# Later sums of PE, the token sum inside gate and up, y ahead of the output weight, and rounding without a mask, in a linear attention and FFN layer

## The chip, the cores and the metric

The kernel runs on one core of a Trainium2 chip. The metric is the time on the device in microseconds (us). Each run gives one time; a profiled execution gives a trace of every engine besides. Engines: PE (TensorE, matmul), DVE (VectorE), ACT (ScalarE), POOL (GpSimd), SP (the queue that issues the transfers).

## The reference

One layer over x of 2 x 1024 tokens with 512 features, in float32. The weights of the FFN are rounded to float8 e4m3 before they are used.

```python
xn = layernorm(x)                                  # [2, 1024, 512]
Q, K, V = split(einsum('bsd,ed->bse', xn, W_in) + b_in)
Q, K = rope(Q, 256), rope(K, 256)
A = sum over tokens of (K / max(norm(K), 1e-12)) * V      # [2, 512]
s = einsum('bsd,ed->bse', A[:, None, :] * Q, W_out) + b_out + xn
gate = silu((xn @ fp8(gate_w)) * gate_scale)       # fp8: to e4m3 and back
up = (xn @ fp8(up_w)) * up_scale                   # 512 -> 1536
g = silu(((gate * up) @ fp8(down_w)) * down_scale) # 1536 -> 512
out = x + s * g
```

## The kernel before, in words

The 2048 tokens are worked on as NCH = 4 chunks of 512 tokens (TPC = 4 tiles of 128); two chunks are one batch. Activations are kept as a sum of two 16-bit halves (high and low), and so are the weights W_in and W_out, scaled by a power of two. One product of 128x128 by 512 columns is one matmul; a block takes 8 of them (gate, up), 12 (k, v, q, out) or 24 (down).

The order in chunk 0: norm and transposes, k and v for the 8 tiles of batch 0 (kv_first), gate and up for the 12 blocks of 128 hidden features (gate_up), 4 query blocks (queries), the token sum (sum_tokens), the down projection, the output projection. Chunk 1 has gate_up, queries, down and output; chunk 2 has k and v too.

Chunk 0 also prepares the weights, which arrive in 13 pieces of 1 MB through three buffers (raw). A piece is loaded when the one three places before it has been converted. A piece of gate_w, up_w or down_w has four blocks (n = 0 to 35 in all): ACT scales a block up by 2^20 into `magic` (bfloat16, scale_up), and DVE rounds two blocks at a time (quantise, indices shortened here):

```python
made[n] = done(dve.tensor_scalar(m, m, EXPONENT_16, HALF_BIT_16, ALU.bitwise_and, ALU.bitwise_or))
summed[n] = done(dve.scalar_tensor_tensor(msum, magic, MAGIC_MIN, raw, ALU.max, ALU.add))
dve.scalar_tensor_tensor(quantised, magic, MAGIC_MIN, msum, ALU.max, ALU.subtract)
```

Which blocks are rounded at which step is set by hand: ROUND_KV for the 8 tiles, ROUND_GU for the 12 gate/up blocks, ROUND_Q for 4 more steps. ACT runs two steps ahead (SCALE_LEAD). The steps 8 to 19 belong to gate/up blocks 0 to 11, the steps 20 to 23 follow gate_up on DVE, two blocks each.

The sums of squares of the weights give bounds for the scales. ACT squares a piece, DVE adds up (add_squares, `ssqp`), and PE adds over the partitions by a small matmul with ones (sum_partitions) into the bank `sums`; DVE takes the result (take_sums) and goes on with piece_scale or ffn_scale. The order of the sums is the list SUMS, and each waits until the one before it has been taken. In gate_up, PE issues sum_partitions behind the block that SUMS_AT names, and DVE issues add_squares behind the rounding of the block before the one that NORMS_AT names. ffn_scale(n) stands ahead of fuse block 4n, and piece_scale("q") and weight_low("q") follow fuse blocks 8, 9 and 10.

Block i of gate/up: PE fills a bank of ring_a (gate, 2 banks) and one of ring_b (up, 4 banks). ACT applies silu to the gate (L609), DVE multiplies by up (fuse_block, L941), ACT takes the high half (L615), and in chunk 0 POOL takes the low half (fuse_low, L519). silu of block i waits for fuse block i - 2, and gate block i waits for silu of block i - 2. Up block i waits until the bank has been read four places before.

A is the token sum: POOL adds the tiles (add_kv), PE sums over partitions with four small matmuls (sum_tokens, L1210), ACT copies the result to `asum`, DVE finds its largest value, PE sums that over partitions ("a0", "a1"), and DVE makes the scaled `asc` (scale_a). y = asc * q: y_high on ACT (L667), y_low on DVE (L1012), both ahead of output. POOL rotates two of the four query blocks first (rotate_q, L493 to L501). wo (the output weight) is split by weight_high("o") and weight_low("o") in the same stretch, and ACT scales `wd` in three parts (scale_down, L594), one for each of the three cuts of the down projection of chunk 0.

## Time and profile before

| | us |
|---|---|
| median of 3 runs (lowest, highest) | 491.47 (491.09, 491.49) |
| the profiled execution | 490.96 |
| its span | 489.4 |
| PE busy | 435.3 (89%) |
| DVE busy | 271.6 (56%) |
| POOL busy | 201.7 (41%) |
| ACT busy | 198.6 (41%) |

The span runs from the first to the last instruction of the profile; the profiled execution's own time is 1.6 us longer. Times of instructions below count from the start of the span. A row of the timeline gives start, duration, engine, line, operation, output<-inputs, count, and in brackets how long the engine stood idle before it and what ended that. "x2" is two instructions merged into one row. Two that follow one another overlap a little in their records, so that the distance between starts says what one costs.

### The profile page before, as it was taken

Reading aid. Unit: us, or ns where it says so; the run is one execution under the profiler, and the core shown is the slowest. Engines: PE = TensorE matmul, PEld = TensorE weight load, DVE = VectorE, ACT = ScalarE, POOL = GpSimd, SP = SyncE. Lnnn points to the kernel's source line nnn. Section 1 sums busy time; section 2 is a strip of 40 time slices with the busy share of each in tenths; the row PEclk is TensorE's granted clock in tenths of the full one; section 3 lists DMA queues with packets and bytes.
Section 4 is the critical chain, followed back from the end, with each engine's and each line's share of the span. In section 5 each row is a group of like instructions: output and inputs, shape, how many; then the busy total and the mean of one; then the engine's idle time right before and its main releaser. Section 6 shows DMA issues by size and latency. Waiting matters only on the chain.

```text
span 489.4 us, 5846 instructions
## 1 busy us (share of the span) xinstructions
PE 435.3 (89%) x2076; PEld 201.7 (41%) x2084; DVE 271.6 (56%) x476; ACT 198.6 (41%) x380; POOL 201.7 (41%) x272
## 2 busy tenths in 40 slices
PE   0599985295999879999999999999999999999996
PEld 0344432142444434444444444444444444444442
DVE  5799997978797465633133447534430453341416
ACT  3867546554577251454431012454111503333510
POOL 5069998231255053420551586220884430002700
PEclk9999999598999989999999999999999999999999
DMA  8940222162051016000000700000000031000002
GB/s 289 338 147 1 87 86 86 25 233 86 11 197 52 1 45 213 1 1 0 3 21 6 231 0 1 0 1 1 1 0 1 0 111 62 1 1 1 1 0 86
DMA packets 15389, 29.75 MB, mean 61 GB/s; under 512 B 1536, under 2 KB 1536, under 8 KB 15360
## 3 DMA queue, kind: packets, MB, share of 16 engines
q1 hardware_dynamic: 15360, 29.38, 18.1%
q8 instruction: 16, 0.26, 0.2%
q14 instruction: 13, 0.11, 0.1%
HBM read 25.18 MB, written 4.19 MB: 60 GB/s over the span
## 4 chain that ended last, share of the span: by engine, by line
PE 72%; DVE 2%; ACT 1%; issue 1%; ACTq 0%; DVEq 0%
PE ring_b L1143 30%; PE ring_a L1143 23%; PE ring_b L1199 9%; PE ring_b L1198 8%; PE turn L1118 1%; DVE kv_or_y L1012 1%; ACT fu_hi L615 1%; ACT xt_lo L557 0%; ACT xt_hi L556 0%; PE ring_a L1210 0%; PE sums L1138 0%; DVE gate_work L941 0%; DVE yy L1023 0%; ACT kv_or_y L667 0%; DVE yy L1027 0%
## 5 line engine op out<-in xcount | busy, mean ns | idle before, releaser
L609 ACT ACTIVATE gate_work<-ring_a,ngs 128x512 f32<-128x512 f32 x48 | 32.9, 686 | 108.7 <-PE ring_a L1143 108.7
L1143 PE MATMUL ring_a<-xt_hi,wg 128*128 128x512 f16 x192 | 74.7, 389 | 1.0 <-ACT gate_work L609 1.0
L1143 PE MATMUL ring_a<-xt_lo,wg 128*128 128x512 f16 x192 | 74.5, 388 | 0.0
L1199 PE MATMUL ring_b<-wd,fu_lo 128*128 128x512 bf16 x192 | 72.8, 379 | 0.5
L1143 PE MATMUL ring_b<-xt_hi,wu 128*128 128x512 f16 x192 | 72.8, 379 | 0.0
L1143 PE MATMUL ring_b<-xt_lo,wu 128*128 128x512 f16 x192 | 72.8, 379 | 0.0
L1198 PE MATMUL ring_b<-wd,fu_hi 128*128 128x512 bf16 x184 | 69.7, 379 | 0.0
L947 DVE TENSOR_TENSOR fu_lo<-gate_work,fu_hi 128x512 f16<-128x512 f32 x36 | 24.9, 692 | 68.1 <-ACT fu_hi L615 68.1
L1143 PE MATMUL ring_b<-wi_hi,xt_hi 128*128 128x512 f16 x128 | 49.0, 383 | 1.2 <-DVE kv_or_y L893 1.2
L1143 PE MATMUL ring_b<-wi_lo,xt_hi 128*128 128x512 f16 x128 | 49.0, 383 | 0.0
L1143 PE MATMUL ring_b<-wi_hi,xt_lo 128*128 128x512 f16 x128 | 49.0, 383 | 0.0
L1143 PE MATMUL ring_b<-wo_hi,kv_or_y 128*128 128x512 f16 x128 | 39.7, 387 | 5.6 <-DVE raw L979 5.6
L941 DVE SCALAR_TENSOR_TENSOR gate_work<-ring_b,nus,gate_work 128x512 f32<-128x512 f32 x48 | 35.7, 744 | 11.3 <-PE ring_b L1143 10.9
L615 ACT ACTIVATE fu_hi<-gate_work 128x512 f16<-128x512 f32 x48 | 29.8, 621 | 14.0 <-DVE gate_work L941 14.0
L601 ACT ACTIVATE kv_or_y<-kv_or_y 128x512 f32<-128x512 f32 x16 | 10.1, 630 | 61.3 <-DVE kv_or_y L884 61.3
L508 POOL TENSOR_TENSOR raw<-raw,bo_row 128x512 f32<-128x512 f32 x16 | 20.3, 1298 | 35.4 <-ACT raw L642 35.4
L493 POOL TENSOR_TENSOR gate_work<-x_in,cosf 128x512 f32<-128x512 f32 x4 | 6.5, 1623 | 68.4 <-ACT x_in L651 68.4
L519 POOL TENSOR_TENSOR fu_lo<-gate_work,fu_hi 128x512 f16<-128x512 f32 x12 | 15.5, 1290 | 39.6 <-ACT fu_hi L615 39.6
L867 DVE SCALAR_TENSOR_TENSOR msum<-yy,raw 128x512 f32<-128x512 bf16 x36 | 30.1, 876 | 0.0
L1143 PEld LDWEIGHTS ring_a<-xt_hi,wg 128*128 128x128 f16 x192 | 19.6, 102 | 23.7 <-issue 1.7
L513 POOL TENSOR_TENSOR yy<-yy,raw 128x512 f32<-128x512 f32 x12 | 15.2, 1263 | 32.7 <-DVE yy L1027 32.7
L1118 PE MATMUL turn<-ident,xn_hl 128*128 128x128 f16 x128 | 11.4, 241 | 19.4 <-ACT xt_lo L557 10.8
(129 smaller groups left out, 780.8 us busy)
## 6 DMA issues: line engine op xcount, KB each, us to landing
x_in<-x SPq DMA_DIRECT2D x16, 256.0 KB, 3.9
raw<-x SPq DMA_DIRECT2D x16, 256.0 KB, 2.8
out<-yy SPq DMA_DIRECT2D x16, 256.0 KB, 2.3
raw<-w_in_t SPq DMA_DIRECT2D x3, 1024.0 KB, 7.7
raw<-gate_w SPq DMA_DIRECT2D x3, 1024.0 KB, 5.8
raw<-up_w SPq DMA_DIRECT2D x3, 1024.0 KB, 5.2
raw<-down_w SPq DMA_DIRECT2D x3, 1024.0 KB, 5.3
raw<-w_out_t SPq DMA_DIRECT2D x1, 1024.0 KB, 5.3
```

Source lines behind the costliest of these rows:

```text
L508: pool.tensor_tensor(xb[:, t % TPC, :], xb[:, t % TPC, :], bo_row[:, :], ALU.add).then_inc(xb_ready, 1)
L513: pool.tensor_tensor(yy[:, t % 3, :], yy[:, t % 3, :], xf[:, t % TPC, :], ALU.add).then_inc(out_ready, 1)
L519: pool.tensor_tensor(fu_lo[:, i, :], fuse[:, n % 2, :], fu_hi[:, i, :], ALU.subtract)\
L609: nc.scalar.activation(silu_g[:, n % 2, :], ring_a[at_a("gate", j, i) % NA][:, :], ACT.Silu, scale=ngs[:, i:i + 1]).then_inc(silu_ready, 1)
L615: nc.scalar.activation(fu_hi[:, i, :], fuse[:, n % 2, :], ACT.Copy).then_inc(fu_hi_ready, 1)
L867: summed[n] = done(dve.scalar_tensor_tensor(msum[:, n % 2, :], magic[:, n % NMAGIC, :], MAGIC_MIN, raw_of(key)[:, n % KC, :], ALU.max, ALU ...
L941: dve.scalar_tensor_tensor(fuse[:, n % 2, :], ring_b[b % NB][:, :], nus[:, i:i + 1], silu_g[:, n % 2, :], ALU.mult, ALU.mult).then_inc(fus ...
L947: dve.tensor_tensor(fu_lo[:, i, :], fuse[:, n % 2, :], fu_hi[:, i, :], ALU.subtract)\
L1118: last = pe.transpose(turn[:, h, k, :], xn_hl[:, t % 2, h, k * P:(k + 1) * P], ident[:, :])
L1143: last = pe.matmul(dst, lhs, rhs, start=start and n == 0, stop=stop and n == len(terms) - 1)
L1198: pe.matmul(dst[:, :], fu_hi[:, i, c:c + P], wd[:, i, :], start=(i == 0), stop=False)
L1199: last = pe.matmul(dst[:, :], fu_lo[:, i, c:c + P], wd[:, i, :], start=False, stop=(i == IB - 1))
```

## The change

1. PE issues the sums of f1, f2 and q one gate/up block later (SUMS_AT 3, 7, 8 in place of 2, 6, 7). The places of DVE's add_squares stay.
2. ffn_scale(0) on DVE stands ahead of take_v of the last tile, not behind the whole of kv_first.
3. Rounding takes the magnitude: ACT scales up with Abs in place of Copy, and DVE's mask over `magic` falls away, one operation for each of the 36 blocks.
4. The token sum of batch 0 (sum_tokens) stands behind gate/up block 9 and writes into `sums`; ring_a has no place for it any more. DVE reads it directly (take_tokens, behind weight_low of q at block 10), and ACT's copy falls away. The sum "a0" stands behind query block 1, and scale_a(0) behind rounding step 20. For batch 1 the places stay, with take_tokens in place of ACT's copy.
5. In chunk 0, scale_down(0) and scale_down(1) stand behind gate/up block 10 and query block 3. y_high and y_low of chunk 0 stand ahead of the split of the output weight: blocks 2 and 3, then the squares of "o", then blocks 0 and 1, then scale_down(2) and the split. The product of two inverse scales becomes output_scale.

```diff
@@ -69,7 +66,7 @@
-RING_A = ([("gate", 0, i) for i in range(IB)] + [("q", 0, m) for m in range(KC)] + [("asum", 0, 0)]
+RING_A = ([("gate", 0, i) for i in range(IB)] + [("q", 0, m) for m in range(KC)]
           + [("gate", 1, i) for i in range(IB)] + [("q", 1, m) for m in range(KC)])
@@ -264,7 +260,7 @@
         MAXIMA = [("scales", 0, 1), ("a0", 1, 1), ("a1", 2, 1)]
-        SUMS = ["k", "v", "scales", "f0", "f1", "f2", "q", "o", "a0", "a1"]
+        SUMS = ["k", "v", "scales", "f0", "f1", "f2", "q", "t0", "a0", "o", "t1", "a1"]
         COL = {name: first for name, first, _ in MAXIMA}
@@ -272,7 +268,7 @@
         NORMS_AT = {2: "f1", 6: "f2", 7: "q"}
-        SUMS_AT = {2: "f1", 6: "f2", 7: "q"}
+        SUMS_AT = {3: "f1", 7: "f2", 8: "q"}
         SUMMED = [key for _, pieces in NORMS for key in pieces]
@@ -455,7 +451,7 @@
                     if t:
-                        pool.wait_ge(a_full, at_a("asum", 0, 0) + 1)
+                        pool.wait_ge(sum_full, SUMS.index("t0") + 1)
                     pool.tensor_copy(kv_sum[:, :], kk[:, t % NK, :]).then_inc(kv_added, 1)
@@ -575,7 +571,7 @@
                         act.wait_ge(rounded, n - NMAGIC + 1)
-                    nc.scalar.activation(magic[:, n % NMAGIC, :], raw_of(key)[:, k, :], ACT.Copy, scale=MAGIC_UP)\
+                    nc.scalar.activation(magic[:, n % NMAGIC, :], raw_of(key)[:, k, :], ACT.Abs, scale=MAGIC_UP)\
                         .then_inc(scaled_up, 1)
@@ -625,6 +621,8 @@
                             weight_high(("q", 0), 2 * (i - 8), 2 * (i - 7))
+                        if i == 10:
+                            scale_down(0)
                     elif j + 1 < NCH:
@@ -653,13 +651,13 @@
                             scale_up(*round_range(TPB + IB + m + SCALE_LEAD))
-                        if m % 2:
-                            scale_down(m // 2)
-            def y_high(j):
+                        if m == 3:
+                            scale_down(1)
+            def y_high(j, blocks=(2, 3, 0, 1)):
                 act.wait_ge(asc_ready, j // 2 + 1)
-                for m in (2, 3, 0, 1):
+                for m in blocks:
                     if m < 2:
@@ -705,15 +703,13 @@
                 if j == 0:
+                    y_high(j, (2, 3))
                     sum_squares(("o", 0))
+                    y_high(j, (0, 1))
                     scale_down(2)
                     weight_high(("o", 0))
-                if j % 2 == 0:
-                    a = at_a("asum", j, 0)
-                    act.wait_ge(a_full, a + 1)
-                    nc.scalar.activation(asum[:, j // 2, :], ring_a[a % NA][:, 0:KC], ACT.Copy)\
-                        .then_inc(asum_ready, 1)
-                y_high(j)
+                else:
+                    y_high(j)
                 for t in range(j * TPC, (j + 1) * TPC):
@@ -852,16 +848,11 @@
                     blocks = range(pair, min(pair + 2, n1))
-                    made, summed = {}, {}
-                    for n in blocks:
-                        m = magic[:, n % NMAGIC, :].bitcast(U16)
-                        dve.wait_ge(scaled_up, n + 1)
-                        made[n] = done(dve.tensor_scalar(m, m, EXPONENT_16, HALF_BIT_16, ALU.bitwise_and,
-                                                         ALU.bitwise_or))
+                    summed = {}
                     for n in blocks:
                         wait_raw(dve, key)
-                        dve.wait_ge(dve_done, made[n])
+                        dve.wait_ge(scaled_up, n + 1)
                         if n >= 2:
@@ -926,6 +917,8 @@
                         times_v(t - 1)
+                    if t == TPB - 1:
+                        ffn_scale(0)
                     take_v(t)
@@ -965,6 +958,8 @@
                             weight_low(("q", 0), 2 * (i - 9), 2 * (i - 8))
+                        if i == 10:
+                            take_tokens(0)
                     elif j + 1 < NCH and i < TPC + 1:
@@ -979,13 +974,16 @@
-            def scale_a(b):
...
-                c, y = COL[f"a{b}"], SC[f"y{b}"]
-                dve.wait_ge(asum_ready, b + 1)
+            def take_tokens(b):
+                c = COL[f"a{b}"]
+                take_sums(asum[:, b, :], f"t{b}", 1.0, 0.0)
                 then(dve.tensor_reduce(mx[:, c:c + 1], asum[:, b, :], AX_X, ALU.max, apply_absolute_value=True))
                 dve.tensor_tensor(mx2[:, c:c + 1], mx[:, c:c + 1], mx[:, c:c + 1], ALU.mult).then_inc(part_max, 1)
+            def scale_a(b):
+                c, y = COL[f"a{b}"], SC[f"y{b}"]
                 m = mr[:, c:c + 1]
@@ -993,8 +991,11 @@
                     .then_inc(asc_ready, 1)
                 then(dve.reciprocal(inv[:, y:y + 1], scl[:, y:y + 1]))
+            def output_scale(b):
+                y = SC[f"y{b}"]
                 then(dve.tensor_tensor(inv[:, y:y + 1], inv[:, y:y + 1], inv[:, SC["o"]:SC["o"] + 1], ALU.mult))
@@ -1006,8 +1007,9 @@
-            def y_low(j):
-                for n, m in enumerate((2, 3, 0, 1)):
+            def y_low(j, n0=0, n1=KC):
+                for n in range(n0, n1):
+                    m = (2, 3, 0, 1)[n]
                     dve.wait_ge(y_hi_ready, KC * j + n + 1)
@@ -1052,21 +1054,28 @@
                     kv_first()
-                    ffn_scale(0)
                 elif j == 2:
...
                 if j == 0:
-                    for m in range(KC):
+                    quantise(*round_range(TPB + IB))
+                    scale_a(0)
+                    for m in range(1, KC):
                         quantise(*round_range(TPB + IB + m))
+                    y_low(0, 0, 2)
                     add_squares("o")
+                    y_low(0, 2, 4)
                     piece_scale("o")
                     weight_low(("o", 0))
-                if j % 2 == 0:
-                    scale_a(j // 2)
-                y_low(j)
+                    output_scale(0)
+                else:
+                    if j == 2:
+                        take_tokens(1)
+                        scale_a(1)
+                        output_scale(1)
+                    y_low(j)
                 take_down(j)
@@ -1178,6 +1185,8 @@
                         sum_partitions(SUMS_AT[i])
+                    if j == 0 and i == 9:
+                        sum_tokens(0)
@@ -1203,12 +1212,12 @@
-                dst = fill_a("asum", 2 * b, 0)
                 pe.wait_ge(kv_added, TPB * (b + 1))
-                pe.wait_ge(consts_ready, 2)
+                pe.wait_ge(sum_taken, SUMS.index(f"t{b}"))
                 for m in range(KC):
-                    last = pe.matmul(dst[:, m:m + 1], kv_sum[:, m * P:(m + 1) * P], ones[:, 0:1], start=True, stop=True)
-                last.then_inc(a_full, 1)
+                    last = pe.matmul(sums[:, m:m + 1], kv_sum[:, m * P:(m + 1) * P], ones[:, 0:1], start=True,
+                                     stop=True)
+                last.then_inc(sum_full, 1)
@@ -1220,6 +1229,8 @@
                     products(dst[:, :], terms).then_inc(a_full, 1)
+                    if j == 0 and m == 1:
+                        sum_partitions("a0")
@@ -1259,11 +1270,9 @@
                 queries(j)
-                if j % 2 == 0:
-                    sum_tokens(j // 2)
+                if j == 2:
+                    sum_tokens(1)
                 down(j)
-                if j == 0:
-                    sum_partitions("a0")
                 output(j)
```

## Rows read from the trace of the kernel before

**Rows 1.** The page, busy time, share of the span and instructions of each engine.

```profile
PE 435.3 (89%) x2076; PEld 201.7 (41%) x2084; DVE 271.6 (56%) x476; ACT 198.6 (41%) x380; POOL 201.7 (41%) x272
```

**Rows 2.** The waits of TensorE (PE), longest first: us in total, times, longest.

```profile
PE sums L1138 <- DVE ssqp L774: 20.6, 3, 14.3
...
PE ring_b L1143 <- DVE raw L979: 5.6, 1, 5.6
```

**Rows 3.** Busy time in stretches: PE, PEld, DVE, ACT, POOL, PEclk, DMA, GB/s.

```profile
80.00:137.00 57.00, 36.88 (x156) 16.03 (x155) 46.96 (x100) 28.69 (x58) 17.35 (x18) 0.85 0.29 101
```

**Rows 4.** Timeline of PE: start us, us, instruction [idle before, releaser].

```profile
95.27 0.59 PE L1138 MATMUL sums<-ssqp,ones 128*128 128x2 f32 x2 [14.32 <-DVE ssqp L774]
...
116.14 0.59 PE L1138 MATMUL sums<-ssqp,ones 128*128 128x2 f32 x2 [4.79 <-DVE ssqp L774]
...
122.66 0.35 PE L1138 MATMUL sums<-ssqp,ones 128*128 128x1 f32 x2 [1.00 <-DVE rnorm L779]
```

**Rows 5.** The chain that ended last, in order of time: start, us, what.

```profile
116.72 3.21 PE ring_a L1143 x8
...
136.85 10.53 PE ring_a L1143 x48
147.39 0.89 PE ring_a L1210 x8
...
174.89 11.84 PE ring_b L1143 x48
186.73 1.73 PE ring_a L1143 x8
```

**Rows 6.** Timeline of DVE (VectorE), 76 to 138 us.

```profile
81.73 1.68 DVE L901 SCALAR_TENSOR_TENSOR kv_or_y<-kv_or_y,krn 128x512 f32<-128x512 f32 x1 [2.38 <-POOL kv_or_y L444]
...
86.20 0.75 DVE L941 SCALAR_TENSOR_TENSOR gate_work<-ring_b,nus,gate_work 128x512 f32<-128x512 f32 x1
86.87 0.49 DVE L859 TENSOR_SCALAR yy<-yy 128x512 uint16<-128x512 uint16 x2
87.27 2.24 DVE L867 SCALAR_TENSOR_TENSOR msum<-yy,raw 128x512 f32<-128x512 bf16 x2
...
91.70 1.28 DVE L867 SCALAR_TENSOR_TENSOR msum<-yy,raw 128x512 f32<-128x512 bf16 x2
...
101.02 0.75 DVE L941 SCALAR_TENSOR_TENSOR gate_work<-ring_b,nus,gate_work 128x512 f32<-128x512 f32 x1 [2.34 <-PE ring_b L1143]
...
121.70 0.75 DVE L941 SCALAR_TENSOR_TENSOR gate_work<-ring_b,nus,gate_work 128x512 f32<-128x512 f32 x1 [2.08 <-PE ring_b L1143]
...
126.53 0.75 DVE L941 SCALAR_TENSOR_TENSOR gate_work<-ring_b,nus,gate_work 128x512 f32<-128x512 f32 x1 [2.52 <-PE ring_b L1143]
...
135.16 1.64 DVE L802 SCALAR_TENSOR_TENSOR wi_lo<-raw,scl,wi_hi 128x512 f16<-128x512 f32 x2
```

**Rows 7.** Timeline of DVE, 137 to 200 us.

```profile
144.67 3.43 DVE L867 SCALAR_TENSOR_TENSOR msum<-yy,raw 128x512 f32<-128x512 bf16 x2
...
156.34 0.14 DVE L774 TENSOR_REDUCE ssqp<-ssq 128x1 f32<-128x4 f32 x1
...
171.41 2.74 DVE L1012 SCALAR_TENSOR_TENSOR kv_or_y<-x_in,asc,kv_or_y 128x512 f16<-128x512 f32 x4 [0.60 <-ACT kv_or_y L667]
```

**Rows 8.** Timeline of POOL (GpSimd), the rotation of q of chunk 0.

```profile
143.19 2.69 POOL L493 TENSOR_TENSOR gate_work<-x_in,cosf 128x512 f32<-128x512 f32 x1 [3.42 <-ACT x_in L651]
...
152.67 1.40 POOL L501 TENSOR_TENSOR x_in<-gate_work 128x512 f32<-128x512 f32 x1
```

**Rows 9.** Timeline of ACT (ScalarE), third scaling of wd.

```profile
156.45 2.56 ACT L594 ACTIVATE wd<-wd,row_inv 128x512 bf16<-128x512 bf16 x4 [3.35 <-DVE wd L875]
```

**Rows 10.** Groups of instructions by line, shapes apart.

```profile
L859 DVE TENSOR_SCALAR yy<-yy 128x512 uint16<-128x512 uint16 x36 | 10.6, 336 | 0.0
...
L609 ACT ACT_TABLE_LOAD x1 | 1.3, 1283 | 0.0
```

**Rows 11.** The page, DMA issues: KB each, median us to landing.

```profile
raw<-down_w SPq DMA_DIRECT2D x3, 1024.0 KB, 5.3
```

12 lines of the change are left out of this document (3 added, 9 removed).

## The prediction

> **What bounds the kernel now.** I read the page first, then the waits of PE, then PE's busy time by stretch, then the timelines of PE, DVE, ACT and POOL between 60 and 190 us. The page says that PE is busy 89% of the span and no other engine over 56% [rows 1], so the kernel is bound by PE, and the change can only take back time in which PE stands still or runs at its lower clock. The waits of PE say where it stands still: 20.6 us in three waits of the small matmul at L1138 for DVE's `ssqp` (the sums of the weights' squares), and 5.6 us ahead of one product that waits for DVE [rows 2]. The windows place the most of it: between 80 and 137 us PE is busy 36.88 of 57 us, at a mean granted clock of 0.85 [rows 3]. The timeline names the sums: f1 costs 14.32 us, f2 4.79 us, q 1.00 us [rows 4]; the third `ssqp` wait is f0's, 20.6 - 14.3 - 4.8 = 1.5 us. After the waits for f1 and f2 the next eight products come at half speed: 3.21 us for 8 after f2, against 1.73 us for 8 at full clock, so 1.5 us more for each; and the 48 products of the first output take 11.84 us [rows 5] where 48 x 0.216 = 10.4 us is their pace, again 1.5 us. That is the lower level, 1.2 GHz in place of 2.4 GHz, behind a stretch in which PE did nothing. In sum PE loses 1.5 + 14.3 + 4.8 + 1.0 + 5.6 + 3 x 1.5 = 31.7 us ahead of 187 us; from there on it hardly stops.
>
> PE waits in program order. f1's sum stands behind gate/up block 2, but DVE makes its operand only after it has rounded the second pair of blocks of step i = 1, at 95.2 us. DVE is late because it runs without a pause from the last k/v tile on, and yet it idles 2.34, 2.08 and 2.52 us later on, when it waits for the up blocks [rows 6] which PE has behind the sums. So the two engines wait for each other in turn. That is what the change touches.
>
> **The change part by part.** I replay chunk 0 with the durations of the rows, in the order of the new code.
>
> *ffn_scale(0) ahead of take_v(7).* Times_v(7) starts at 81.73 us because POOL's rotation ends there; DVE idled 2.38 us before it. Then the scale of f0 took 86.20 - 81.73 - 1.68 = 2.8 us before fuse block 0 [rows 6]. Moved ahead, the scale stands in front of take_v(7), which began at about 78.6 us; the two take at most 2.8 + 0.7 us, to 82.1, and I take 81.7, since POOL's operations there are shorter. Fuse 0 starts at 83.4 us: 2.8 us gained. The bank of v(7) is let go 2 us later, at 81.1 us, and is wanted by up block 3 at about 83 us: nothing. If POOL's blocking of these two-input operations fills the hole again, the worst is 1 us back.
>
> *No mask.* There are 36 masks, 10.6 us in all [rows 10]. From one start to the next a pair costs 87.27 - 86.87 = 0.40 us [rows 6]. Eight pairs lie between fuse 0 and the low half of the q weight: 3.2 us. Six pairs lie in the k/v phase. There POOL's rotation fixes times_v(7), for which DVE waits [rows 6], so I give them nothing; the bounds are 0 and 6 x 0.40 = 2.4 us of gain. Copy turned into Abs is one ACTIVATE for another; the price of a table load stands among the rivals.
>
> *Sums of f1, f2, q one block later.* PE does gate/up 3 ahead of sum f1, two more blocks of 1.73 us [rows 5], and so DVE finds up 3 ready. From fuse 0 to the end of weight_low(q) DVE takes 136.8 - 86.20 = 50.6 us. Take off the three waits for PE, 6.9 us, and eight mask pairs, 3.2 us: 40.5 us. What may come back is contention with POOL: a pair of additions takes 2.24 us beside POOL's fu_lo and 1.28 us alone [rows 6], so 0.96 us for each meeting, and DVE will now work where it used to idle. I give it two such meetings, 1.9 us (bounds: 0, since three idle places could also meet nothing, and five, 4.8 us). So weight_low(q) ends at 83.4 + 40.5 + 1.9 = 125.8 us, where it ended at 136.8. Is PE there by then? It has gate/up 3 done at 84.8 us, waits for sum f1 until 92.2 us (7.4 us, with the 1.5 us of half speed, both in DVE's shadow), has up 7 at 107.6 us, waits until about 109.5 us for f2, does block 8, waits about 1 us for q behind ffn_scale(2), and ends block 11 at 109.5 + 4 x 3.45 + 1 + 0.9 (the token sum) + 0.5 (two sums) = 125.7 us. The two engines are level. The queries start at 126.0 us, not 136.85 [rows 5]: 10.9 us gained.
>
> *Token sum and scale of A.* The four matmuls move from behind the queries (0.89 us on PE [rows 5]) into block 9; ACT's copy of A falls away and DVE reads the sums itself. `sum a0` follows query 1. PE stands still for neither: A's last addition follows times_v(7) at 83.4 us, the operand of a0 is ready at 126.6 us, and the sum stands at about 131.4 us. What waits behind it in DVE is the rounding of step 21; DVE gets there at 131.4, so it waits 0.3 us. The scale costs its eight small operations, 1.3 us, in the same place as work that nobody waits for yet.
>
> *The stretch of queries and down.* PE: queries 10.5 us, a0 0.2, so the down projection starts at 136.7. It is 96 matmuls at 0.216 = 20.7 us in three cuts of 6.9, which begin at 136.7, 143.6 and 150.5 and end at 157.6 us with sum o in between. DVE has three rounding steps left from 133.0 us: 12 two-input operations at 0.6 us are 7.3 us. POOL's rotation of q (six operations, 143.19 to 154.07 before [rows 8]) starts as soon as two queries are out, at 132 us, and now meets all of these. Before, DVE needed 156.34 - 144.67 = 11.7 us for two steps less one mask [rows 7], which alone are 4 x 1.21 + 0.4 = 5.2 us; the meeting costs 6.4 us. I keep it whole: DVE ends at 133.0 + 7.3 + 6.4 = 146.7 us. ACT then scales the third part of `wd`, 2.56 us [rows 9], to 149.4: 1.1 us ahead of the third cut. The second part is ready at 142 against 143.6. These margins are thin; the rest is not.
>
> *y ahead of the output weight.* y_high and y_low no longer stand behind weight_low(o) but beside the down projection; y is ready at about 149.5. Sum o comes at 150.6, piece_scale 1 us, weight_high 2.6 us, the last weight_low at 155.4, 2 us ahead of the end of down. So the first output starts at 157.6 without the wait and at full clock: 10.4 us, to 168.0 us. It ended at 186.73 [rows 5]. Before, it was y_low at 171.41 to 174.1 [rows 7] that held it. If y's cover were gone, its 2.7 + 2.6 us would be back on the path.
>
> *Moved loads.* SP's loads wait for conversions, which all come earlier: `d` 2 is asked for at the end of step 16, about 121.5, lands in 5.3 us [rows 11], and is read at 129; `o` is asked for at 126 and read at 143. Nothing. The second batch has the same order of work with one small ACT operation less and a wait that was hidden: nothing.
>
> Sum: 186.7 - 168.0 = 18.7 us. By parts: 10.9 up to the queries, 0.9 - 0.2 for the token sum, 5.6 + 1.5 for the wait and the slow output. Against the profiled execution's 490.96 us this gives 472.3; the median of the runs is 491.47, 0.5 us above it, so I forecast 472.8 us. Each meeting with POOL more or less is 1 us; the main case alone is 470.8 to 475.5.
>
> **Rivals.** *The weights of down come late.* If the three roundings stay in contact with POOL for twice the time (another 6.4 us), the third part of `wd` is ready at 155.8, PE stands 5.3 us and then runs its first eight products 1.5 us slower: 472.8 + 6.8 = 479.6. For it: two margins of 1 to 2 us, and all three steps now lie in the rotation. Against: the rotation itself is only 10.9 us long.
>
> *ACT takes DVE's place in gate and up.* silu of block i also waits for fuse i - 2, and ACT now has scale_down(0), 2.56 us, inside block 10. If DVE's 6.9 us of waits merely turn into waits for silu, that much of the gain is not there, less the 1.9 us that I have put down for contention: 477.8. Against: ACT is busy 28.69 of the 57 us [rows 3].
>
> *The k/v phase shortens too.* The mask reads and writes 512 two-byte elements in 0.28 us and its pairs stretch to 336 ns in the mean [rows 10], so it may itself hold POOL up. With six pairs off and POOL moving up with them, fuse 0 starts up to 2.4 us earlier, and with no meetings another 1 us (PE then binds): 469.4. The Trainium skill, GPSIMD Engine Reference, section Specifications, says that VectorE contends with GpSimd for the SBUF interface in a 2-port perf mode or with two SBUF inputs. By that rule the mask would be one of the contenders, and this rival would hold; the trace shows the second half of the rule, the 2.24 against 1.28 us.
>
> *Slower: Abs lives in another table.* ACT loads Silu's table once, 1.28 us, and none after it [rows 10]. If Abs is not in Silu's table, each of the eight groups of scale_up among the silus needs a load there and one back, with one more later 17 loads, 21.8 us of ACT. 
>
> *The sums only hand the stall on.* If DVE's chain is as long as before, PE's 14.3 us reappear a block later, and nothing is gained by more than 0.2%. Against it stand DVE's three waits for PE, which are real.
>
> **How the numbers follow.** Main case 0.60; weights of down late 0.13; ACT's turn 0.11; k/v shorter 0.11; Abs table 0.03; handed on 0.02. The range 469.5 to 479.0 holds the main case, nearly all of ACT's turn and k/v shorter, and half of the late weights. The limit of what a measurement tells from no change is about 0.2%, 1 us: faster 0.95, same 0.02, slower 0.03.
>
> **What would show it.** PE's wait at sum f1 falls to about 7 us, f2's to 2 us, and DVE shows no wait for up blocks between fuse 2 and fuse 8. Queries start at 126 us, and L859 is gone. No wait of PE stands between the queries and the first gate block of chunk 1, and the first output runs 48 products in 10.4 us at clock 1.00; a wait of the down projection for ACT L594 would be the first rival. From the first gate block of chunk 1 to the end both traces should take the same 304 us. The prediction is wrong if the DVE chain from fuse 0 to weight_low(q) isn't near 42 us, if fuse 0 doesn't start near 83.4 us, or if ACT shows more than two table loads.

## The result, and the profile after

| | before | after |
|---|---|---|
| median (lowest, highest), us | 491.28 (490.57, 491.49) | 469.23 (468.05, 469.45) |
| runs | 4 | 4 |
| profiled execution, us | 490.96 | 469.43 |

The ratio is 0.9549, with a 95% interval of 0.9529 to 0.9568. The change takes 22.05 us off. The forecast was 472.8 us, which is 18.7 us less than before, with a range of 469.5 to 479.0 us. The direction and the main mechanism were right, and the time lies 0.3 us below the range.

The page after, against [rows 1]: PE is busy for the same time, in a shorter span.

```profile
PE 434.3 (93%) x2084; PEld 201.2 (43%) x2084; DVE 263.1 (56%) x442; ACT 197.7 (42%) x378; POOL 199.8 (43%) x272
```

The waits of PE (us in total, times, longest), against [rows 2]: the waits for `ssqp` fall from 20.6 to 7.3 us, and no wait ahead of the output is left.

```profile
PE sums L1145 <- DVE ssqp L770: 7.3, 2, 6.1
```

The same stretch as [rows 3], columns as there: PE is now busy 48.6 of 57 us, and DVE 54.8.

```profile
80.00:137.00 57.00, 48.56 (x221) 22.11 (x220) 54.77 (x94) 35.24 (x68) 25.80 (x19) 0.94 0.31 111
```

The timeline of PE, against [rows 4]: f1, f2 and q cost 6.15, 1.18 and 1.05 us, where they cost 14.32, 4.79 and 1.00. Only f1's is still followed by products at half speed, 0.43 us from start to start.

```profile
88.83 0.59 PE L1145 MATMUL sums<-ssqp,ones 128*128 128x2 f32 x2 [6.15 <-DVE ssqp L770]
...
89.66 0.63 PE L1150 MATMUL ring_a<-xt_lo,wg 128*128 128x512 f16 x1
90.08 0.63 PE L1150 MATMUL ring_a<-xt_hi,wg 128*128 128x512 f16 x1
...
106.57 0.38 PE L1145 MATMUL sums<-ssqp,ones 128*128 128x2 f32 x2 [1.18 <-DVE ssqp L770]
...
111.48 0.35 PE L1145 MATMUL sums<-ssqp,ones 128*128 128x1 f32 x2 [1.05 <-DVE rnorm L775]
```

The chain, against [rows 5]: queries at 123.08 us, not 136.85; 48 products of the output in 10.36 us, not 11.84; the first gate block of chunk 1 at 165.16 us, not 186.73.

```profile
123.08 5.35 PE ring_a L1150 x24
128.55 5.20 PE ring_a L1150 x24
...
154.80 10.36 PE ring_b L1150 x48
165.16 1.73 PE ring_a L1150 x8
```

The timeline of DVE, against [rows 6]. Fuse block 0 follows times_v(7) by 1.60 us, not 4.47. The first pair of additions behind fuse 1 is short (1.28), the later pair of subtractions is one that met POOL (2.24). None of the three waits for an up block is left; the only wait of DVE in gate/up is 0.91 us, for ACT, at fuse 11.

```profile
79.31 1.67 DVE L892 SCALAR_TENSOR_TENSOR kv_or_y<-kv_or_y,krn 128x512 f32<-128x512 f32 x1 [0.96 <-POOL kv_or_y L440]
80.91 0.74 DVE L934 SCALAR_TENSOR_TENSOR gate_work<-ring_b,nus,gate_work 128x512 f32<-128x512 f32 x1
...
86.22 1.28 DVE L858 SCALAR_TENSOR_TENSOR msum<-yy,raw 128x512 f32<-128x512 bf16 x2
...
94.35 2.24 DVE L866 SCALAR_TENSOR_TENSOR wg<-yy,msum 128x512 f16<-128x512 bf16 x2
...
121.37 1.65 DVE L798 SCALAR_TENSOR_TENSOR wi_lo<-raw,scl,wi_hi 128x512 f16<-128x512 f32 x2
...
124.38 0.75 DVE L934 SCALAR_TENSOR_TENSOR gate_work<-ring_b,nus,gate_work 128x512 f32<-128x512 f32 x1 [0.91 <-ACT gate_work L605]
```

ACT, against [rows 9], and the row of PE that waits for it: the third part of `wd` is ready at 144.89 + 2.55 = 147.44 us. PE waits for it ahead of the sum of wo, which begins at 147.49 us; the third cut of the down projection follows at 147.74 us. From PE's last product to that sum it is 0.31 us; in the kernel with y behind the output weight, whose third part is ready at 146.07 us, it is 0.22. So the part came 0.1 us late.

```profile
144.89 2.55 ACT L590 ACTIVATE wd<-wd,row_inv 128x512 bf16<-128x512 bf16 x4
...
147.18 0.38 PE L1208 MATMUL ring_b<-wd,fu_lo 128*128 128x512 bf16 x1
147.49 0.38 PE L1145 MATMUL sums<-ssqp,ones 128*128 128x1 f32 x2
```

Behind gate/up, against [rows 7, 8]: y_low is done by 146 us, where it ended at 174.1, and the rotation of q starts at 129.4 us. The three roundings beside it take from 130.81 to 143.3 us, 12.5 us (forecast 13.7).

```profile
130.81 3.33 DVE L858 SCALAR_TENSOR_TENSOR msum<-yy,raw 128x512 f32<-128x512 bf16 x2
...
144.69 1.40 DVE L1014 SCALAR_TENSOR_TENSOR kv_or_y<-x_in,asc,kv_or_y 128x512 f16<-128x512 f32 x2
```

```profile
87.54 2.18 POOL L515 TENSOR_TENSOR fu_lo<-gate_work,fu_hi 128x512 f16<-128x512 f32 x1 [3.65 <-ACT fu_hi L611]
...
129.41 1.27 POOL L489 TENSOR_TENSOR gate_work<-x_in,cosf 128x512 f32<-128x512 f32 x1 [1.74 <-ACT x_in L649]
```

The first row of POOL is fu_lo beside the subtractions that start at 87.42 us: DVE took its 1.28 us for the pair, and POOL's operation was drawn out from 1.15 us, its time alone, to 2.18. I call it a meeting when one of the two engines is held up by the other like this.

The groups, against [rows 10]: the masks are gone, and ACT loads a table at its first instruction and at the first silu, and never again.

```profile
L547 ACT ACT_TABLE_LOAD x1 | 1.3, 1283 | 0.7 <-PEq L1316 0.7
...
L605 ACT ACT_TABLE_LOAD x1 | 1.3, 1283 | 0.0
```

### The profile page after: what moved, and what is told of

Its sections match the earlier page's. It is cut to its first block, busy times and chain, and to the rows that moved or that the text cites. A ratio compares the mean times of both kernels' runs of the same rounds, so it can differ in the third digit from the quotient of the medians.

```text
span 467.8 us, 5820 instructions
## 1 busy us (share of the span) xinstructions
PE 434.3 (93%) x2084; PEld 201.2 (43%) x2084; DVE 263.1 (56%) x442; ACT 197.7 (42%) x378; POOL 199.8 (43%) x272
## 3 DMA queue, kind: packets, MB, share of 16 engines
q1 hardware_dynamic: 15360, 29.38, 18.9%
## 4 chain that ended last, share of the span: by engine, by line
PE 71%; POOL 10%; DVE 7%; issue 5%; ACT 4%; DMA 1%; SPq 0%; DVEq 0%; POOLq 0%; ACTq 0%
PE ring_b L1150 30%; PE ring_a L1150 22%; PE ring_b L1207 9%; PE ring_b L1208 9%; POOL kcos L435 2%; POOL ksin L436 2%; DMA raw<-w_in_t 1%; POOL krn L445 1%; POOL kv_sum L458 1%; PE turn L1125 1%; DVE msum L858 1%; DVE wi_lo L798 1%; POOL kv_or_y L439 1%; POOL kv_or_y L440 1%; DVE gate_work L934 1%
## 5 line engine op out<-in xcount | busy, mean ns | idle before, releaser
L1150 PE MATMUL ring_a<-xt_hi,wg 128*128 128x512 f16 x192 | 73.7, 384 | 1.6 <-ACT gate_work L605 1.6
L1207 PE MATMUL ring_b<-wd,fu_hi 128*128 128x512 bf16 x192 | 72.8, 379 | 0.0
L1150 PE MATMUL ring_b<-wo_hi,kv_or_y 128*128 128x512 f16 x128 | 38.7, 379 | 0.0
L611 ACT ACTIVATE fu_hi<-gate_work 128x512 f16<-128x512 f32 x48 | 29.8, 622 | 12.2 <-DVE gate_work L934 12.2
L489 POOL TENSOR_TENSOR gate_work<-x_in,cosf 128x512 f32<-128x512 f32 x4 | 5.1, 1266 | 66.7 <-ACT x_in L649 66.7
L858 DVE SCALAR_TENSOR_TENSOR msum<-yy,raw 128x512 f32<-128x512 bf16 x36 | 31.4, 912 | 0.1
L515 POOL TENSOR_TENSOR fu_lo<-gate_work,fu_hi 128x512 f16<-128x512 f32 x12 | 16.7, 1394 | 28.6 <-ACT fu_hi L611 28.5
L1150 PEld LDWEIGHTS ring_b<-xt_hi,wu 128*128 128x128 f16 x192 | 18.9, 99 | 23.0 <-issue 0.6
L1150 PEld LDWEIGHTS ring_b<-xt_lo,wu 128*128 128x128 f16 x192 | 18.9, 99 | 22.9 <-issue 0.6
```

The source lines that it names most:

```text
L515: pool.tensor_tensor(fu_lo[:, i, :], fuse[:, n % 2, :], fu_hi[:, i, :], ALU.subtract)\
L611: nc.scalar.activation(fu_hi[:, i, :], fuse[:, n % 2, :], ACT.Copy).then_inc(fu_hi_ready, 1)
L858: summed[n] = done(dve.scalar_tensor_tensor(msum[:, n % 2, :], magic[:, n % NMAGIC, :], MAGIC_MIN, raw_of(key)[:, n % KC, :], ALU.max, ALU ...
L1150: last = pe.matmul(dst, lhs, rhs, start=start and n == 0, stop=stop and n == len(terms) - 1)
L1207: pe.matmul(dst[:, :], fu_hi[:, i, c:c + P], wd[:, i, :], start=(i == 0), stop=False)
```

## The experiments

All compute the whole result. Times are medians of 4 to 8 runs where a ratio stands, against the kernel before, run beside them on the same chip. Three chips were used, and before took 491.69 us beside the first four experiments below, 491.68 beside the next four, 491.13 beside the mask in the k/v phase, fu_lo on DVE, fuse block 0 first and both, and 490.86 beside the rest. Losses against after are taken from its second set of runs, 469.24 us; between sets a difference under about 1.5 us is not clear of the noise. Marks inside a trace come from one profiled execution each. "k/v" is the distance from the first take of k to the start of times_v(7), "chain" that from fuse block 0 to the end of weight_low(q), both read from the timeline of DVE.

**The sums later, alone (from the kernel before).**

```diff
-        SUMS_AT = {2: "f1", 6: "f2", 7: "q"}
+        SUMS_AT = {3: "f1", 7: "f2", 8: "q"}
```

> The kernel before with the sums of f1, f2 and q one gate/up block later, and nothing else. If the step 'sums one block later' is right, DVE no longer waits for the up blocks (6.9 us), fuse block 0 stays at about 86 us, the queries start about 6 us earlier than at 136.85, and the time is about 485.5 us. If the sums only hand the stall on, the time stays at 491 us.

Measured: 488.91 us, ratio 0.9937 (0.9914 to 0.9960). DVE has no wait for an up block, yet the chain falls only from 50.6 to 46.6 us, 4.0 for 6.9 us of waits: each of the eight rounding steps now holds one row of 2.24 us. PE's wait at f1 is 10.3 us. Neither expectation held: the step is right, but a part of what DVE no longer waits for PE it now waits for POOL.

**No mask, alone (from the kernel before).**

```diff
-                    nc.scalar.activation(magic[:, n % NMAGIC, :], raw_of(key)[:, k, :], ACT.Copy, scale=MAGIC_UP)\
+                    nc.scalar.activation(magic[:, n % NMAGIC, :], raw_of(key)[:, k, :], ACT.Abs, scale=MAGIC_UP)\
...
-                        made[n] = done(dve.tensor_scalar(m, m, EXPONENT_16, HALF_BIT_16, ALU.bitwise_and,
-                                                         ALU.bitwise_or))
```

> The kernel before with Abs and without the mask, and nothing else. Theory one (the k/v phase is shorter without the mask, because POOL or DVE gets through it faster): from the first take of k to fuse block 0 it takes 1.3 us less than before, then 2.4 us less up to the queries, together about 487.6 us. Rival (POOL fixes that phase and the 1.3 us were something else): only the 2.4 us, about 489 us. Abs costs no table load in either.

Measured: 488.90 us, ratio 0.9941 (0.9914 to 0.9969). k/v is 51.23 us, against 52.35 before. In the chain DVE still waits 2.90, 2.51 and 2.51 us for up blocks. The k/v phase is shorter, as the first theory said, but the time is the rival's 489 us: how much of the phase's 1.1 us reaches the end this run doesn't show. Each of these two edits is worth 2.8 us by itself, with an uncertainty of 1.2 to 1.4 us.

**The mask back, in the kernel after.** The edit above, reversed.

> The changed kernel with Copy and the mask back. By theory one, 1.3 us more in the k/v phase, 8 pairs of 0.40 us more up to the queries, and the third part of wd, which is only 0.2 us ahead of its cut in the changed kernel, comes 1.2 us late or more: about 475 us. By the rival, without the 1.3 us, 473.7 us. If the margins of the down projection were wider than the trace says, 1.5 us less than either.

Measured: 478.31 us, ratio 0.9731 (0.9711 to 0.9752): 9.1 us slower than after, and 3 us more than either expectation allowed. The queries start 7.1 us later (130.16 us). k/v is 52.41 us. The chain is 47.3 us in place of 42.1: 5.2 us for eight mask pairs that themselves cost 3.2. What the additional 2 us are, DVE and POOL show together:

```profile
88.57 0.48 DVE L858 TENSOR_SCALAR yy<-yy 128x512 uint16<-128x512 uint16 x2
88.97 1.28 DVE L866 SCALAR_TENSOR_TENSOR msum<-yy,raw 128x512 f32<-128x512 bf16 x2
90.18 2.24 DVE L874 SCALAR_TENSOR_TENSOR wu<-yy,msum 128x512 f16<-128x512 bf16 x2
```

```profile
89.89 1.38 POOL L518 TENSOR_TENSOR fu_lo<-gate_work,fu_hi 128x512 f16<-128x512 f32 x1 [4.25 <-ACT fu_hi L614]
```

The mask moves the subtractions back by 0.4 us, and now POOL's fu_lo, which begins at 89.89 us inside the second addition, gets its turn ahead of the first subtraction (90.18). In each of the eight steps one pair takes 2.24 us, 0.96 more than alone, and POOL's operation takes 1.2 to 1.7 us. In addition PE now waits for `wd`:

```profile
148.88 0.39 PE L1215 MATMUL ring_b<-wd,fu_hi 128*128 128x512 bf16 x1 [1.14 <-ACT wd L593]
...
156.23 0.38 PE L1153 MATMUL sums<-ssqp,ones 128*128 128x1 f32 x2 [0.27 <-ACT wd L593]
```

**The kernel after, again.**

> The changed kernel once more, for a second profile. It tells whether the 1.15 us by which its first take of k came earlier than in the kernel before (28.23 against 29.38 us) belong to the kernel or to the execution. If they vary from one execution to the next (the second tile of x landed late in the profile of before), the first take lies somewhere between 28 and 29.5 us and the rest of the trace has the same distances; if they belong to the kernel, it lies at 28.2 us again. The time is 469.2 us.

Measured: 469.24 us, ratio 0.9550 (0.9529 to 0.9570). The queries start at 123.05 us and the first gate block of chunk 1 at 165.13 us, within 0.03 us of the first time, although the first take of k comes at 28.46 us and not at 28.23.

**A reduction in the mask's place.** From after: in front of each pair of additions DVE takes a maximum over part of `magic`, which nothing reads.

```diff
+                    for n in blocks:
+                        dve.wait_ge(scaled_up, n + 1)
+                        done(dve.tensor_reduce(scrap[:, n:n + 1], magic[:, n % NMAGIC, 0:130], AX_X, ALU.max))
```

> The changed kernel with a reduction of 130 elements of one operand, whose result nobody uses, where each mask stood: about the same 0.2 us of DVE, but one input and no fast mode. Theory one (the mask costs through the interface that it shares with POOL, and by what it lets meet): the k/v phase stays at 51.1 to 51.3 us from the first take of k to times_v(7), fuse 0 to the end of the low half of q costs 8 x 0.4 = 3.2 us more than the changed kernel's 42.1, about 45.3, and the time is about 473. Rival (it is only DVE's time and the order that it makes): 52.4 us and 47.3 us as with the mask back, and about 478 us.

Measured: 471.68 us, ratio 0.9596 (0.9561 to 0.9631), 2.4 us over after, though the reductions cost 0.39 us a pair from start to start, as the masks do. k/v is 51.89 us. The chain is 42.7 us, only 0.6 over after. Neither expectation held. Here POOL mostly loses: the same fu_lo takes 2.58 and 3.01 us.

```profile
88.12 0.47 DVE L855 TENSOR_REDUCE scrap<-yy 128x1 f32<-128x130 bf16 x2
88.51 1.28 DVE L862 SCALAR_TENSOR_TENSOR msum<-yy,raw 128x512 f32<-128x512 bf16 x2
89.71 1.28 DVE L870 SCALAR_TENSOR_TENSOR wu<-yy,msum 128x512 f16<-128x512 bf16 x2
```

```profile
89.43 2.58 POOL L516 TENSOR_TENSOR fu_lo<-gate_work,fu_hi 128x512 f16<-128x512 f32 x1 [3.65 <-ACT fu_hi L612]
...
106.43 3.01 POOL L516 TENSOR_TENSOR fu_lo<-gate_work,fu_hi 128x512 f16<-128x512 f32 x1 [3.22 <-ACT fu_hi L612]
```

So the mask's cost is not its length alone: in the same place and as long, the mask leaves the subtractions at 2.24 us and the reduction at 1.28. Which engine starts first doesn't explain it. fu_lo begins 0.29 us ahead of the subtractions with the mask and 0.28 us ahead with the reduction, both times inside the second addition. Counting all cases in which fu_lo begins inside one rounding and the next rounding follows at once, DVE lost six of six in the first trace of before, with the mask; with the reduction POOL lost four of six. Whether the kind of the operation decides, or small shifts too fine for the records, isn't shown.

**ffn_scale(0) back behind the k/v phase.** From after.

```diff
-                    if t == TPB - 1:
-                        ffn_scale(0)
                     take_v(t)
...
                     kv_first()
+                    ffn_scale(0)
```

> The changed kernel with the scale of f0 back behind the whole of the first k/v phase. By the prediction's step the scale's 1.9 to 2.8 us stand between times_v(7) and fuse 0 again, and all of it is on the path, since DVE sets the start of the queries: fuse 0 at 83 to 83.7 us and about 471.7 us. Rival (PE is level with DVE and hides it): under 470 us.

Measured: 471.78 us, ratio 0.9604 (0.9573 to 0.9634), 2.5 us over after. Fuse block 0 follows times_v(7) by 4.49 us and starts at 83.47 us. The chain is 41.1 us, so 1 us of the 2.9 comes back there, and the queries start at 124.60 us. The profiled execution, 470.91 us, is the fastest of the four; the others took 0.7 to 1.6 us more.

**Sums, ffn_scale and no mask, without the token sum and y.** The parts of the diff around take_tokens, scale_a, sum_tokens, y_high and y_low are as before.

> The changed kernel without its parts 4 and 5: sums one block later, the scale of f0 moved and no mask, but token sum, scale of A and y as before. Up to the queries it should be the changed kernel (123 us, less 0.9 us of PE work that is moved back). Then the token sum is 0.9 us on PE, and behind the down projection come the old 5.6 us of wait and 1.5 us of half speed: 469.2 + 5.6 + 1.5 + 0.2 = 476.5 us. Rival (the parts depend on one another, so that the stretch of the token sum is not worth 7.1 us by itself): outside 475 to 478 us.

Measured: 478.76 us, ratio 0.9741 (0.9707 to 0.9776). So the three parts up to the queries give 12.9 us together, where one by one they give 2.8, 2.8 and (taken back) 2.5, in sum 8.1; the token sum and y give the other 9.5. The time lies outside the 475 to 478 us of the expectation, on the rival's side: the token sum and y are worth more than the 7.1 us put down for them. No run takes back the token sum alone. The queries start at 124.14 us, 1.1 us later than in after, from a first take of k at 29.60 us; behind them the kernel has the old wait:

```profile
162.19 0.58 PE L1139 MATMUL ring_b<-wo_hi,kv_or_y 128*128 128x512 f16 x1 [5.62 <-DVE raw L976]
```

**y behind the output weight, all else as after.**

```diff
-                    y_high(j, (2, 3))
                     sum_squares(("o", 0))
-                    y_high(j, (0, 1))
                     scale_down(2)
                     weight_high(("o", 0))
+                y_high(j)
...
-                    y_low(0, 0, 2)
                     add_squares("o")
-                    y_low(0, 2, 4)
                     piece_scale("o")
                     weight_low(("o", 0))
+                    y_low(0)
                     output_scale(0)
```

> The changed kernel with y behind the split of the output weight again, the early token sum and scale of A kept. In the changed kernel the split ends at 152.4 us and the down projection at 154.7. y_high then ends at about 154.0 and y_low at 154.8 to 155.5: at most 1 us of wait, 469.2 to 470.2 us. If instead the order of y and split is what takes away the wait of 5.6 us, it comes back with its half speed: 474 us or more.

Measured: 472.50 us, ratio 0.9622 (0.9593 to 0.9652), 3.3 us over after. Neither expectation held, for neither named what waits:

```profile
149.59 2.74 DVE L795 SCALAR_TENSOR_TENSOR wo_lo<-raw,scl,wo_hi 128x512 f16<-128x512 f32 x4 [0.87 <-ACT wo_hi L583]
152.25 2.73 DVE L1011 SCALAR_TENSOR_TENSOR kv_or_y<-x_in,asc,kv_or_y 128x512 f16<-128x512 f32 x4
154.90 1.22 DVE L996 TENSOR_TENSOR inv<-inv 128x1 f32<-128x1 f32 x1
156.16 2.48 DVE L971 TENSOR_TENSOR raw<-ring_b,ds_row 128x512 f32<-128x512 f32 x4
```

```profile
157.00 0.38 PE L1146 MATMUL ring_b<-wo_hi,kv_or_y 128*128 128x512 f16 x1 [2.30 <-DVE raw L971]
```

y is complete at 154.98 us, 0.3 us after PE ends the down projection (154.70). But the first output block needs a bank of ring_b that take_down (L971) has to read, and take_down is queued behind y_low and a one-element operation that took 1.22 us. PE waits 2.3 us, of which y alone would have made 0.3, and its 48 products take 12.2 us in place of 10.4. The profiled execution, 473.47 us, is the slowest of the four. In before, too, [rows 2] name DVE's `raw`, which is take_down. But there y was late itself: PE stood from 169.27 to 174.89 us, y_low ended at 174.15 [rows 7], and take_down added the last 0.7 us.

**The mask in the k/v phase alone.** From after; both blocks of a pair are masked ahead of the first addition, which waits for both.

> The changed kernel with the mask back in the k/v phase alone (12 blocks), none in gate and up. By theory one the phase from the first take of k to times_v(7) is 52.4 us again in place of 51.1 to 51.2, the rest of the trace as in the changed kernel, and the time 470.4 us: this is the term that the prediction set to nothing. Rival (the shorter phase is taken up by slack further on, since PE and DVE are level at the start of the queries): 469.2 to 469.6 us.

Measured: 473.33 us, ratio 0.9643 (0.9616 to 0.9671), 4.1 us over after. k/v is 55.57 us, longer than with all masks (52.4), so neither expectation was put to the test. DVE never idles in it; additions, subtractions and masks are all stretched beside POOL:

```profile
67.75 0.75 DVE L859 TENSOR_SCALAR yy<-yy 128x512 uint16<-128x512 uint16 x2
68.53 2.51 DVE L867 SCALAR_TENSOR_TENSOR msum<-yy,raw 128x512 f32<-128x512 bf16 x2
70.96 1.81 DVE L875 SCALAR_TENSOR_TENSOR wg<-yy,msum 128x512 f16<-128x512 bf16 x2
```

This doesn't isolate the mask's length, since its form isn't quite that of before. Of the 4.5 us by which the phase is longer than in after, the masks by their price in gate/up (0.40 us a pair) are 6 x 0.40 = 2.4; the other 2.1 us are stretched operations.

**fu_lo of chunk 0 on DVE.** From after: no operation of POOL is left beside the roundings of gate/up.

```diff
                 for i in range(IB):
-                    if j == 0 and i:
-                        fuse_low(j, i - 1)
...
-                if j == 0:
-                    fuse_low(j, IB - 1)
...
             def gate_up(j):
                 for i in range(IB):
-                    if j and i:
+                    if i:
                         fuse_low(j, i - 1)
...
-                if j:
-                    fuse_low(j, IB - 1)
+                fuse_low(j, IB - 1)
```

> The changed kernel with the low halves of fuse of chunk 0 made by DVE, as in the later chunks, and not by POOL. DVE takes 0.6 us for each of ten up to the queries, 6.1 us, and no longer meets POOL there, which in the changed kernel costs it about 7 us between fuse 0 and the queries. If a meeting costs what the rows say, the chain is 41 to 41.5 us in place of 42.1, and the time 468.3 to 469 us. If the meetings are a smaller cost than these rows show, the time is 470 us or more.

Measured: 468.52 us, ratio 0.9537 (0.9512 to 0.9562). DVE does 12 operations more of 0.68 us, ten of them in the chain, and still the chain is 40.7 us, 1.4 shorter than in after: every pair of roundings but the first takes 1.28 us. The time is as expected, but not clear of after's.

**The mask back, with fu_lo on DVE.** The two edits together.

> The changed kernel with Copy and the mask back and with the low halves of fuse made by DVE: POOL is silent between fuse 0 and the queries. If the 2 us that the mask costs there beyond its own 8 x 0.40 us are additional meetings with POOL, they are gone: the chain from fuse 0 to the end of the low half of q is 40.7 + 3.2 = 43.9 to 44.3 us (the first mask meets POOL's last addition), against 47.3 with POOL. If the mask has another cost, it is 46 us. The time is about 474 us in the first case, 476 in the second.

Measured: 474.27 us, ratio 0.9663 (0.9640 to 0.9686). The chain is 43.98 us, 3.24 more than without the mask, which is the masks' own 8 x 0.40. Beside POOL's fu_lo it was 5.2. The expectation held: with POOL away, the surplus is gone, so the surplus was made by meetings with POOL:

```profile
88.55 0.48 DVE L854 TENSOR_SCALAR yy<-yy 128x512 uint16<-128x512 uint16 x2
88.95 1.28 DVE L862 SCALAR_TENSOR_TENSOR msum<-yy,raw 128x512 f32<-128x512 bf16 x2
90.15 1.28 DVE L870 SCALAR_TENSOR_TENSOR wu<-yy,msum 128x512 f16<-128x512 bf16 x2
```

**Fuse block 0 ahead of times_v(7).** From after: fuse_block(0, 0) in front of the last times_v in kv_first.

> The changed kernel with fuse block 0 ahead of times_v(7), in the 0.96 us in which DVE waits for POOL's rotation. DVE's chain is 0.66 us shorter: fuse 0 at 78.3 us, about 468.7 us. Rival (PE is the bound by then, level to 0.2 us): 469.2 us, no change.

Measured: 469.20 us, ratio 0.9555 (0.9531 to 0.9580): nothing. Fuse 0 starts at 77.94 us, 3 us earlier, and the queries at 123.06 us as before. DVE's work is only reordered, and its first roundings now lose more to POOL: they take from 80.58 to 85.1 us, and fuse 1 starts at 85.02 us (85.56 in after). The outcome is the rival's.

**Both.** Fuse block 0 first, and fu_lo on DVE.

> Both of the two before it: fuse block 0 first and DVE making the low halves. The gains should add, as both are DVE's time ahead of the queries: 467.5 to 468.5 us. If PE binds, no better than the better of the two.

Measured: 468.37 us, ratio 0.9540 (0.9515 to 0.9565). It has the lowest median, 0.9 us under after, and lies where expected, but its interval and that of after overlap for the most part; I don't claim it faster.

**Both kernels again, for the start.** In the first profiles the first take of k starts at 29.38 us before and at 28.23 us after, though nothing that the diff touches comes before it. Here are two more executions of before and one of after:

> The kernel before once more, for its profile. If its first take of k at 29.38 us was a matter of one execution, it lies anywhere between 27.8 and 29.6 us as in the other profiles, the k/v phase has 52.4 us and the stretch from the first take of k to the queries 107.5 us again. If the start belongs to the kernel, it lies at 29.4 us.

> The same once more, for the same question: the start anywhere between 27.8 and 29.6 us, 52.4 us and 107.5 us as before.

> The changed kernel a third time, for its profile: the start anywhere between 27.8 and 29.6 us, the k/v phase 51.1 to 51.2 us, and 94.6 to 95 us from the first take of k to the queries. If the start belongs to the kernel, it lies at 28.2 to 28.5 us.

Measured, with the executions above:

| execution | first k | queries | gate block of chunk 1 | us |
|---|---|---|---|---|
| before | 29.38 | 136.85 | 186.73 | 490.96 |
| before, second | 28.32 | 136.87 | 186.76 | 491.16 |
| before, third | 28.35 | 135.13 | 186.46 | 490.85 |
| after | 28.23 | 123.08 | 165.16 | 469.43 |
| after, third | 27.86 | 123.23 | 165.16 | 469.55 |

The start differs from execution to execution in both kernels, and the end doesn't follow it. The stretch from the first take of k to the queries isn't constant either, as all three expectations had it: it is 107.5, 108.6 and 106.8 us in before, and 95.4 us in the third execution of after, where 94.6 to 95 were expected. Before can start as early as after does, and the difference at the last mark is 21.3 to 21.6 us all the same. In the second execution of before DVE waits 3.03, 2.44 and 2.52 us for up blocks, 1.05 us more than in [rows 6]: the early start went there.

## Why the prediction was wrong

The forecast for the profiled execution was 472.3 us, and it took 469.43, 2.9 us less. Between the marks of the two profiled executions, 1.15 us is the earlier start; 1.27 us the k/v phase; 0.07 us the way to fuse block 0 (1.60 us from times_v(7), forecast 1.67); 0.43 us the stretch from there to the queries (42.17, forecast 42.6); queries to chunk 1 took 42.08 us (forecast 42.0), the rest 304.27 us (before 304.23, "the same"). From the profiled execution to the median I had added 0.5 us, and it is 0.2 less: another 0.7. The range had 3.3 us below the forecast, and 3.6 were needed. The prediction's own sign of being wrong showed too: fuse 0 started at 80.91 us and not near 83.4.

**The step that failed** is "There POOL's rotation fixes times_v(7), for which DVE waits [rows 6], so I give them nothing". The term was set to 0 us, with bounds of 0 and 2.4, and the phase measured 1.27 us shorter (52.35 to 51.08 us); with the mask k/v took 52.15 to 52.41 us in six executions, without it 50.92 to 51.24 in ten. I had read the wait in the last tile, 2.38 us of DVE for POOL, and taken it for all eight. Starts of times_v, in us from the first take of k:

| tile | 0 | 1 | 2 | 3 | 4 | 5 | 6 | 7 |
|---|---|---|---|---|---|---|---|---|
| before | 7.59 | 13.10 | 20.19 | 27.54 | 34.35 | 40.81 | 47.34 | 52.35 |
| after | 7.19 | 12.38 | 19.67 | 26.56 | 33.29 | 39.72 | 46.15 | 51.08 |
| gained | 0.40 | 0.72 | 0.52 | 0.98 | 1.06 | 1.09 | 1.19 | 1.27 |

1.06 of the 1.27 us are gained in the first five tiles, and only 0.2 in the last three, of which [rows 6] show one. In the first tile DVE runs from mask to times_v without a gap. These are the rows of the kernel before, which the prediction leaves out:

```profile
33.63 1.01 DVE L859 TENSOR_SCALAR yy<-yy 128x512 uint16<-128x512 uint16 x2
34.56 1.28 DVE L867 SCALAR_TENSOR_TENSOR msum<-yy,raw 128x512 f32<-128x512 bf16 x2
35.77 1.28 DVE L875 SCALAR_TENSOR_TENSOR wg<-yy,msum 128x512 f16<-128x512 bf16 x2
36.97 0.74 DVE L901 SCALAR_TENSOR_TENSOR kv_or_y<-kv_or_y,krn 128x512 f32<-128x512 f32 x1
```

In the later tiles both engines have a part in it. With the mask DVE never waits in tiles 4 and 5; without it it idles 0.8 us a tile, and a tile takes 6.43 us in place of 6.46 to 6.53. This was the third rival, at half its size, and its half of the gain was real: I gave it 0.11. How much of the 1.27 us is DVE's time and how much the mask's contact with POOL isn't settled: the reduction, as long as the mask, gives 51.89 us, between the two. The Trainium skill, SBUF — State Buffer, section Who interferes with whom, calls the pair of ports that DVE and GpSimd share an exclusive lock; that the k/v phase with the mask placed differently took 55.57 us would fit a matter of turns, but no run here shows who held what.

**The second size that was off** is the 1.9 us for two additional meetings with POOL in the chain. Without them the forecast's chain was 40.5 us. The kernel with ffn_scale(0) back started fuse 0 at 83.47 us, where the forecast had it, and its code from there to the queries is that of after. Its chain was 41.1 us, 0.6 over the 40.5, and its queries began at 124.60 us and not at 126.0. So half of the miss at the queries, 1.4 us, is this term. The other half comes with the earlier fuse 0, which the k/v phase gave by 1.27 us. That this much of it reaches the queries is argued and not shown, since no run takes back the masks of that phase cleanly.

The start, 1.15 us earlier in the sum above, is no share of its own. Four executions have the code of after up to the queries:

| execution | first k | fuse 0 | chain | queries |
|---|---|---|---|---|
| y behind the output weight | 29.29 | 81.96 | 41.15 | 123.17 |
| after, second | 28.46 | 81.29 | 41.70 | 123.05 |
| after | 28.23 | 80.91 | 42.12 | 123.08 |
| after, third | 27.86 | 80.52 | 42.66 | 123.23 |

The first of them started as late as before did, and its queries are no later. What the start took was given back in meetings: they cost 0.6, 1.2, 1.6 and 2.2 us over the 40.5. A part of this can be seen behind fuse 6. These are first the rows of after, then those of its second execution, in which fu_lo begins equally late, 0.17 us behind the subtractions:

```profile
108.30 2.24 DVE L866 SCALAR_TENSOR_TENSOR wd<-yy,msum 128x512 bf16<-128x512 bf16 x2
108.47 1.52 POOL L515 TENSOR_TENSOR fu_lo<-gate_work,fu_hi 128x512 f16<-128x512 f32 x1 [3.18 <-ACT fu_hi L611]
```

```profile
109.23 1.28 DVE L866 SCALAR_TENSOR_TENSOR wd<-yy,msum 128x512 bf16<-128x512 bf16 x2
109.40 2.13 POOL L515 TENSOR_TENSOR fu_lo<-gate_work,fu_hi 128x512 f16<-128x512 f32 x1 [3.17 <-ACT fu_hi L611]
```

The same code in the same places, and once DVE loses 0.96 us, once POOL 0.98. Four executions don't tell whether it is more than luck that their queries agree to 0.2 us.

**What held.** *The sums.* DVE's waits for PE went as forecast, and PE's came to 6.15 us at f1 and 1.18 at f2 (forecast about 7 and 2). That the chain of this execution, 42.1 us, is so near the forecast's 42.4 is in part luck, as the table shows. *ffn_scale* gave 2.9 us at fuse 0 (forecast 2.8), and 2.5 in the end. *Token sum and y* gave 9.5 us between medians, where my terms make 0.7 + 5.6 + 1.5 = 7.8 and the chains 50.76 - 42.08 = 8.7 us from the queries to chunk 1. Half speed after the 5.6 us wait costs 2.3 us in that execution (12.71 against 10.36), not 1.5. The mechanism that I gave for the wait, y, was right for all but its last 0.7 us, which were take_down behind y.

**A margin that was thinner than I said.** The third part of `wd` was to be ready 1.1 us ahead; it came 0.1 us late. DVE ended the roundings at 143.3 us, 3.4 earlier than forecast, but ACT had wo's squares and two blocks of y in front of scale_down(2), which I had not put in its queue. It cost 0.1 us in after, and 1.4 us with the mask back.

**The rivals.** Down's weights late: PE stands 0.1 us for the third part, where this rival had 5.3. ACT's turn: DVE waits for ACT once, 0.91 us, where 5.0 were needed. Abs in another table: two loads in all, none among the 36 roundings; the rule of the Trainium skill, ScalarE: Activation LUTs, section on table sets, that every set holds abs, agrees. Handed on: DVE's three waits are gone, but half of this rival is true of each edit alone. Each gave 2.8 us, since DVE's chain stayed long by meetings in the one and by waits for PE in the other; with the earlier scale they gave 12.9.

## What to carry to other kernels

A row that says who waits for whom holds for its own tile; before an edit is costed at nothing over a loop, look at the first round, the middle and the last. An instruction that runs beside another engine's has no fixed price, for it moves the ones behind it into or out of a meeting: eight pairs of masks, 3.2 us by themselves, cost 5.2, and eight pairs of reductions as long cost 0.6. And one profiled execution is one draw: in the same code the first stage started up to 1.4 us apart, the meetings differed by 1.5 us, and the two made up for each other. Take a term from the distances of two executions, not from the marks of one.
